# A two-block FFN kernel: weight sums, tests and plain block copies laid out anew in the first chunks, and another order in two slots

**Profiler page.** How to read it: one execution, slowest core, us unless ns; L and a number is a source line. 1 busy time by engine, 2 the same in 40 slices (tenths; PEclk the granted TensorE clock), 3 DMA queues, 4 the chain that set the end, 5 groups by cost and what they waited for, 6 DMA issues and landing times.

```text
span 684.8 us, 14133 instructions
## 1 busy us (share of the span) xinstructions
PE 647.9 (95%) x4772; PEld 554.0 (81%) x4772; DVE 455.7 (67%) x676; ACT 295.7 (43%) x535; POOL 67.9 (10%) x124
## 2 busy tenths in 40 slices
PE   7999959869999999999999999999999999999986
PEld 3788858638989799888998889897998889988865
DVE  3886744595846777476774778467774767747666
ACT  4663322113733365334643356333663347433351
POOL 2100183581001000010001000010000100010000
PEclk9999989989999999999999999999999999999998
DMA  7786874639514985078931888149850787318502
GB/s 255 238 303 216 233 182 110 132 135 325 180 54 125 241 297 193 23 214 218 338 103 54 216 253 296 54 125 252 296 177 23 214 225 266 101 53 227 153 2 62
DMA packets 121305, 122.61 MB, mean 179 GB/s; under 512 B 76819, under 2 KB 86947, under 8 KB 121011
## 3 DMA queue, kind: packets, MB, share of 16 engines
q1 hardware_dynamic: 111874, 111.11, 54.7%
q10 hardware_dynamic: 9296, 10.95, 4.9%
q0 software_dynamic: 96, 0.05, 0.1%
HBM read 106.61 MB, written 19.79 MB: 185 GB/s over the span
## 4 chain that ended last, share of the span: by engine, by line
PE 83%; DVE 6%; issue 5%; ACT 2%; POOL 2%; SPq 1%; DMA 0%; ACTq 0%; DVEq 0%; POOLq 0%
PE banks L886 31%; PE accs L701 21%; PE banks L701 7%; PE banks L752 4%; PE banks L753 4%; PE banks L754 4%; PE banks L792 3%; PE banks L764 2%; PE banks L651 2%; PE banks L784 1%; PE banks L783 1%; PE banks L1054 1%; DVE hid_lo L1457 1%; ACT hid_hi L1258 1%; DVE hid L1468 1%
## 5 line engine op out<-in xcount | busy, mean ns | idle before, releaser
L701 PE MATMUL accs<-hid_hi,ffn 128*128 128x512 f32 x352 | 139.5, 396 | 2.3 <-DVE hid_lo L1457 1.3
L701 PE MATMUL accs<-hid_lo,ffn 128*128 128x512 f32 x352 | 138.7, 394 | 0.0
L886 PEld LDWEIGHTS banks<-ffn 128*128 128x128 f32 x792 | 103.7, 190 | 6.8
L886 PE MATMUL banks<-ffn 128*128 128x256 f32 x792 | 107.7, 284 | 0.0
L886 PEld LDWEIGHTS banks<-y_lo,ffn 128*128 128x128 f32 x528 | 70.1, 188 | 17.7 <-ACT hid L1234 13.6
L886 PE MATMUL banks<-y_lo,ffn 128*128 128x256 f32 x528 | 77.2, 286 | 6.0 <-ACT hid L1234 6.0
L1241 ACT ACTIVATE gated<-banks,vecs 128x256 f32<-128x256 f32 x132 | 56.1, 473 | 54.3 <-PE banks L886 48.5
L1457 DVE SCALAR_TENSOR_TENSOR hid_lo<-gated,vecs,hid_hi 128x512 fp32r<-128x512 f32 x68 | 49.4, 750 | 44.6 <-ACT hid_hi L1258 44.6
L701 PEld LDWEIGHTS accs<-hid_hi,ffn 128*128 128x128 f32 x352 | 66.4, 189 | 14.2 <-DVE hid L1468 3.2
L701 PEld LDWEIGHTS accs<-hid_lo,ffn 128*128 128x128 f32 x352 | 66.5, 189 | 9.1
L886 PE MATMUL banks<-y_hi,ffn 128*128 128x256 f32 x528 | 71.2, 287 | 0.3 <-ACT banks L1228 0.3
(11 more groups left out here) (183 smaller groups left out, 950.2 us busy)
## 6 DMA issues: line engine op xcount, KB each, us to landing
ffn<-prep SPq DMA_DIRECT2D x30, 1024.0 KB, 6.4
ffn<-prep SPq DMA_DIRECT2D x30, 768.0 KB, 5.1
xc<-x_cols SPq DMA_DIRECT2D x32, 256.0 KB, 5.2
b_own<-b_split SPq DMA_DIRECT2D x128, 64.0 KB, 3.2
out<-xc SPq DMA_DIRECT2D x32, 256.0 KB, 2.4
xr<-x_rows SPq DMA_DIRECT2D x7, 1024.0 KB, 8.3
a_own<-a_split SPq DMA_DIRECT2D x64, 64.0 KB, 4.2
xc<-ffn_w SPq DMA_DIRECT2D x4, 768.0 KB, 4.2
```

Of the source, the lines that this page charges most:

```text
L701: mm = pe.matmul(psum, lhs[k][exact], part if exact else part.bitcast(F32), start=first and k == 0 and part is hi[k], stop=last and k == n ...
L886: mm = pe.matmul(psum[:, j * W:(j + 1) * W], w if exact else w.bitcast(F32), y if exact else y.bitcast(F32), start=first and j == 0 and k ...
```

**Old kernel.**

| what | value |
|---|---|
| median of 3 runs | 687.36 us (686.44 to 688.17) |
| the profiled execution's own time | 686.6 us |
| its span | 684.8 us |
| TensorE matmul busy | 647.9 us, 95% |
| VectorE, ScalarE, GpSimd busy | 455.7, 295.7, 67.9 us |
| TensorE busy, 253 to 333 us (a fast chunk) | 78.81 of 80 us, granted clock 1.00 |
| TensorE busy, 92 to 100 us | 3.79 of 8 us, granted clock 0.57 |
| TensorE busy, 137 to 143 us | 0.92 of 6 us, granted clock 0.75 |
| the two plain block copies (2816 and 1408 KB) | 15.9 and 21.3 us from issue to landing |

**Computes.**

```python
y   = einsum('bct,bcd->bdt', x, mix_w[idx])          # conditions
g   = (y @ gate_w.T) * gate_s;  u = (y @ up_w.T) * up_s
x1  = x + ((silu(g) * u) @ down_w.T) * down_s
h   = x1 @ W.T + ((x1 @ A[a].T) @ B[a].T) * s[a]     # adapter a of each batch
s_t = max(|h|) / 127 per token;  q = clip(round(h / s_t))
out = x1 + (q * s_t) @ ternary(weight).T + bias
```

**Change tried.** GpSimd no longer waits for chunk 0's products and for a warm-up reduction: it begins the half sums in chunk 0 and makes 14 of them (10 before) ahead of its maximum over h. Their buffers are given in another order, and ScalarE's stores and VectorE's tests of the halves stand at other places. In chunk 1 tile 0's silu and hidden now stand before or among the work on x1. The plain blocks are sent by SyncE's queue after the first adapter loads, and no longer by ScalarE's in chunk 0. In the fast chunks the down products are spread otherwise over slots 3, 4 and the last 5, ScalarE copies slot 3's second sum before its first silu, and VectorE does slot 3's sums and products before most steps of q.

```diff
-    SUMS_AT = {2: (0, 1, 2), 3: (8, 9), 4: (10, 11), 5: (12, 13), 6: (14, 15, 16), 7: (17, 18, 19), 8: (20, 21)}
-    SUMS_IN_H = (3, 4, 5, 6, 7)
-    SUMS_FIRST = 10
+    SUMS_AT = {2: (5, 6), 5: (14,), 6: (15, 16), 7: (17, 18, 19), 8: (20,), 9: (21,)}
+    SUMS_FIRST = 14
...
-        SUM_HOMES = tuple((3, 4, 5, 0, 1)[half % 5] if half < SUMS_FIRST else (2, 3, 4, 5)[(half - SUMS_FIRST) % 4]
-                          for half in range(HALF_TILES))
+        SUM_HOMES = (4, 5, 3, 4, 5, 3, 0, 1, 4, 5, 3, 0, 1, 4, 5, 3, 2, 4, 5, 3, 2, 4)
...  sync
             load_own(0)
+            sp.dma_start(prep[:, :, 0:2, :].rearrange("p i x t -> p i (x t)"), ffn0_w[:, :, 0, :]).then_inc(a_kept, 16)
+            sp.dma_start(prep[:, :, PROD - 1, :], ffn0_w[:, :, 1, W:D]).then_inc(a_kept, 16)
...  tensor, fast_chunk
-                slot(c, 3, exact, downs(c, by_tile(SLOTS[1])[6:] + by_tile(SLOTS[2]), (0, 2, 2, 3, 3)))
-                slot(c, 4, exact, with_ffn(downs(c, by_tile(SLOTS[3]), (0, 0, 0, 0, 3), not last)))
+                slot(c, 3, exact, downs(c, by_tile(SLOTS[1])[6:] + by_tile(SLOTS[2])[:7], (2, 0, 2, 2, 3)))
+                slot(c, 4, exact, with_ffn(downs(c, by_tile(SLOTS[2])[7:] + by_tile(SLOTS[3]),
+                                               (0, 0, 0, 0, 4), not last)))
...
-                late = downs(c, by_tile(SLOTS[4]), (0, 0, 2, 2, 4) if last else (2, 1, 2, 2, 1))
+                late = downs(c, by_tile(SLOTS[4]), (0, 0, 1, 1, 6) if last else (2, 1, 2, 2, 1))
...  scalar, chunk
-                for i in range(TILES):
-                    if i == 0:
-                        x1_high(c - 1)
+                for half in (3, 4):
+                    keep_sums(half)
+                silu(c, 0, False)
+                hid_high(c, 0, False)
+                x1_high(c - 1)
+                for i in range(1, TILES):
                     if i == H_AT:
+                        keep_sums(7)
                         xa_high(c - 1)
-                        for half in SUMS_IN_H[:-1]:
+                        for half in (8, 9, 10, 11):
                             keep_sums(half)
                         for m in range(KD):
                             copy_h((c - 1) * KD + m + 1, m, bank[H_BANKS[m]][:], slice(0, TOK))
-                            if m == 0:
-                                keep_sums(SUMS_IN_H[-1])
+                            if m in (1, 2):
+                                keep_sums(11 + m)
...  scalar, fast_chunk
                 fast_hid_high(c, SLOTS[2][1])
+                keep_sum(c, 3, 1)
                 fast_silu(c, 3, 0)
-                keep_sum(c, 3, 1)
                 fast_silu(c, 3, 1)
...  scalar, chunk 0
-                if i == 8:
-                    act.dma_start(prep[:, :, 0:2, :].rearrange("p i x t -> p i (x t)"), ffn0_w[:, :, 0, :]
-                                  ).then_inc(a_kept, 16)
-                    act.dma_start(prep[:, :, PROD - 1, :], ffn0_w[:, :, 1, W:D]).then_inc(a_kept, 16)
+            for half in range(3):
+                keep_sums(half)
             y_high(1, banks)
...  vector, chunk
+                for half in (3, 4):
+                    test_sums(half)
+                hidden(c, 0, False)
                 x1(c - 1)
+                hid_low(c, 0)
                 x1_low(c - 1)
-                for i in range(TILES):
+                for i in range(1, TILES):
                     if i == H_AT:
+                        test_sums(7)
                         xa_mask(c - 1, (bank[XA_BANK],))
                         xa_low(c - 1)
-                        for half in SUMS_IN_H:
+                        for half in range(8, SUMS_FIRST):
                             test_sums(half)
...  vector, fast_chunk
                 fast_hid_low(c, SLOTS[2][0])
+                fast_hid_low(c, SLOTS[2][1])
+                up_sum(c, 3, 1)
                 quantise_step(n, 0, 0, every)
-                fast_hid_low(c, SLOTS[2][1])
+                fast_hidden(c, 3, 1)
+                up_sum(c, 3, 0)
+                fast_hidden(c, 3, 0)
                 quantise_step(n, 0, 1, every)
                 quantise_step(n, 0, 2, every)
-                up_sum(c, 3, 1)
                 quantise_step(n, 1, 0, every)
-                fast_hidden(c, 3, 1)
-                up_sum(c, 3, 0)
                 quantise_step(n, 1, 1, every)
-                fast_hidden(c, 3, 0)
                 quantise_step(n, 1, 2, every)
...  vector, behind chunk 0
+            for half in (0, 1):
+                test_sums(half)
             y_low(1, banks)
+            test_sums(2)
             make_mask()
...  gpsimd
-            pool.wait_ge(reduce_ready, 2)
-            pool.partition_all_reduce(reduce_warm[:], reduce_warm[:], P, RMAX).then_inc(reduce_ready, 1)
             def sum_half(half):
...
+                if k == 0:
+                    pool.wait_ge(up_done, i + 1)
...
-            pool.wait_ge(acc_done, KD)
             pool.wait_ge(w_lo_done, KD + 2)
             for half in range(SUMS_FIRST):
                 sum_half(half)
```

**Estimate beforehand.** TensorE was taken to set the end, with real holes only in chunk 1. 687.4 - 7.5 - 6.9 - 1 + 2 gave about 674 us, set at 673 for possible gains from the slot's other fills; range 666 to 680 us.

**Outcome.** New time over old: 0.9779, so faster.

| | before | after |
|---|---|---|
| median | 687.05 us (4 runs, 686.44 to 688.17) | 672.12 us (4 runs, 671.19 to 672.5) |
| ratio | 1 | 0.9779, 95% interval 0.9761 to 0.9796 |
| span of the profiled execution | 684.8 us | 669.9 us |

What follows compares the result with a forecast made beforehand.

Steps and rivals of the forecast that it cites:

- The fast chunks: Each fast chunk: 0.98 us wait for ScalarE's copy goes, the microsecond returns as a wait for q; counted as zero.
- The adapter hole: Chunk 1, TensorE's 6.9 us wait for the adapter's down-product: loads start about 6 us earlier, so about 6 us go.
- The clock: Chunk 1, TensorE: about 1.5 us of half clock goes after the adapter wait, about 1 us with the silu and q waits.
- The silu and q holes: Chunk 1, TensorE's waits for ScalarE's silu (2.8 us) and quantised q (4.1 us), 6.9 us together, should nearly go.
- The price: 2 us taken back: the 4.2 MB run beside the sums' stores, whose buffers the last halves before GpSimd's maximum reuse.
- The feared form of it: Slowed stores make GpSimd's maximum 8 us late, chunk 1's second part is lost; with q 1.5 us per fast chunk, about 689 us.

**Why the prediction was right.**

The main cause of the gain of 14.9 us (687.05 to 672.12 us) is that chunk 1 lost its holes on TensorE: it went from 94.46 to 80.11 us. Two parts of the change brought most of it: the place of the plain block copies (6.0 us) and four more half sums ahead of GpSimd's maximum (6.7 us). The fast chunks brought 1.2 us.

**The adapter hole.** The prediction said that TensorE's 6.9 us wait for the adapter weights would go, because the plain weight blocks (4.2 MB, DRAM to DRAM) no longer share the DMA engines with the split copies that the adapter loads wait for, and about 1.5 us of half clock with it. It went: the product starts at 89.71 us instead of 96.21 us. With the copies alone put back the kernel took 678.09 us, 6.0 us more by the ratios, and TensorE waited 7.3 us there again. In that run the three split copies took 12.5 to 14.1 us to land, in the kernel before 5.0 to 11.1 us, in the changed kernel 3.8 to 5.6 us. The Trainium skill, DMA: Bandwidth & Descriptors, "Queues, rings and completion order", says that each DMA engine takes packets in turn from the queue rows that have work; by that rule, ScalarE's copies slow what SyncE sends meanwhile, and the trace agrees (3.8 us to land without them, 12.5 us with them). The start of the loads was a little mis-sized: 4.8 us earlier, not 6; but the batches also followed each other faster, so the last one was issued 6.6 us earlier, and the whole 6.9 us went where 6 were counted.

**The clock.** In the kernel before, TensorE stood idle for 6.9 us, and then its granted clock was low: 0.57 from 92 to 100 us, near its 1.2 GHz level, and the 16 adapter matmuls took 3.41 us. In the kernel after, the granted clock was 1.00 from 76 to 113 us (2.4 GHz), and the same 16 matmuls took 2.07 us. So of the 1.5 us that the prediction counted for the clock here, 1.3 us were there. For the silu and q waits it counted about 1 us of clock; behind the wait for q, 14 matmuls with q took 4.66 us before and 3.20 us after, so it was 1.5 us.

**The silu and q holes.** The prediction said that 2.8 us behind ScalarE's silu and 4.1 us for q would nearly go, as 14 halves are summed before GpSimd's maximum and nothing is asked of it in the tiles behind. The silu wait is gone and the q wait is 0.9 us. A third wait of 1.8 us went with them, which the prediction did not count; it stood in front of the first products with q. With ten halves before the maximum, and the next four asked for at tiles 4 and 5, these were back at 2.8, 4.1 and 1.3 us and the kernel took 679.4 us, 6.7 us more by the ratios.

**The price.** 2 us were taken back for the stores of the sums, which now run beside the 4.2 MB. From 96 to 108 us the DMA engines moved 384 to 388 GB/s, and the median landing of a 256 KB store from w_stage went from 2.7 to 6.4 us. That cost TensorE 1.4 us behind ScalarE's copy of h. It took both parts of the change: the wait was gone with the copies put back, gone with ten halves ahead of the maximum, and 0.2 us with the copies moved alone. Two more waits, 1.0 us for VectorE's low part of the adapter product and 0.9 us for its dequantised tile, also are new. They are not shown to come from the stores: the 0.9 us stayed with the copies put back, and with the copies moved alone and the tests at their old places the one was gone and the other 0.2 us. That points to the tests' new places, but no run changed these by themselves. Together the new waits cost 3.3 us, where the prediction took back 2. The feared form of it, GpSimd's maximum coming late, was near. In the kernel after the reduction started 0.5 us behind VectorE's part. With the copies moved alone, it started 2.9 us behind it; there the silu wait was 4.9 us, and the kernel took 683.05 us, a gain of only 0.6%.

**The fast chunks.** They were counted as zero: 0.98 us won by ScalarE's earlier copy, and given back as a wait for q, whose steps now stand behind slot 3's products on VectorE. Measured: the 0.98 us gone, another wait of 0.2 us gone with it, 1.16 us of new wait for q, and the chunk 0.2 us shorter (79.71 instead of 79.93). The trade was the predicted one: q was set 1.5 us later in the chunk and came 1.3 us later. With VectorE's order alone put back, a chunk took 78.76 us and the kernel 666.61 us, 5.5 us less. With all three edits of the fast chunks put back a chunk took 80.04 us. So VectorE's new order costs 0.95 us a chunk of the 1.28 us that the other two edits bring, and the kernel is slower with it than without.

The sum held in size: chunk 1 was set at 13.4 us and gave 14.35 us, the fast chunks at zero to one microsecond and gave 1.2 us. That it held so closely is in part luck, as its errors had both signs. In chunk 1 the uncounted wait (1.8 us), the rest of the adapter hole (0.9 us) and the clock (0.3 us in all) came on top; the 0.9 us that stayed of the wait for q and 1.3 us more of price went off. The stretch up to the mixing of chunk 1 became 0.6 us longer in this pair of traces (70.66 and 71.30 us). With VectorE's slot order put back, a kernel that has the same first chunks, it was 70.69 us, so the 0.6 us are no effect of the change. There TensorE was granted 1.00 in the first 18 us, against 0.81 in the trace of the changed kernel.

**What to carry to other kernels.**

When an engine needs microseconds to change between two kinds of work, count where it stands idle before the change and who waits after it. Work moved ahead of the change is worth the wait behind it (6.7 us here). An earlier start without more work ahead does not take that wait away: with ten half sums, begun early, TensorE's two waits were what they had been. Bulk transfers belong where no short transfer on the path shares the engines with them; they will slow whatever runs beside them at the new place too, so look there for a buffer that is waited for. And when two orders are changed together and the sum is near zero, try each alone: here ScalarE's order and the spread of the down products gained 1.28 us a chunk, and VectorE's order lost 0.95 us of it.

**What the runs showed of the hardware.**

- GpSimd pays for a change between its tensor operations and its reduction across partitions in both directions. Back from the reduction it took 6.72 to 7.81 us in seven traces. Towards it, the reduction started 6.02 to 6.85 us behind the last sum in the four traces in which the sums ended late, although in one of these VectorE's part had been ready for 2.9 us. With ten half sums ahead of it instead of 14 the engine was free 21.47 us before the reduction, and there it started within 0.3 us of VectorE's end (109.95 us), as it did in the two other traces in which it had been free for 10 us. So the change towards the reduction is made while the engine waits. The Trainium skill, GPSIMD Engine Reference, 2.1 Instruction dispatch, gives about 6 us for the first call of a freshly loaded kernel, with no instruction of its own in the profile. The 6.02 us are near that figure and the way back was longer; no run here shows whether it is such a load that is paid at each change.
- DRAM to DRAM copies of 4.2 MB filled the DMA engines (379 to 388 GB/s from 92 to 108 us) for some 20 us, and 256 KB stores beside them took up to 8 us instead of 2.7 us, although they were issued on another queue.
